# A transformer block on eight cores: the last wait of most instructions carried by the instruction itself

## The edit

Waiter gets a second method, `on`, which puts the wait into the instruction. It is used for the last wait ahead of most instructions; any waits ahead of that one stay instructions of their own. The waits on a chain's PSUM bank are carried by the chain's first matmul, those of the scores by the first matmul of a half, those of the attention round by its first matmul after the exp or the mask. Two kinds of chain, WO and BR, keep their wait instruction.

```diff
...
 
+    def on(self, inst, sem, value):
+
+        if value > self.seen.get(sem.num, 0):
+            inst.wait_op(sem, value, "sem-ge")
+            self.seen[sem.num] = value
+        return inst
+
 
...
             return buf[:, :].rearrange("p (c t) -> p c t", c=8)[:, :, t * 128:(t + 1) * 128]
+
+        def filled(key):
+            return full[bank[key]], nth[key] + 1
 
...
                                   skip_group_check=True)
+                    if c == 0 and nth[s[:4]]:
+                        w.on(mm, free[f], nth[s[:4]])
                     if c == 7:
...
                     if s.c0 == 0:
-                        if nth[key]:
+                        if nth[key] and s.kind in ("WO", "BR"):
                             w.wait_ge(free[f], nth[key])
...
                     for j in range(2):
-                        if after_exp[a, j]:
-                            w.wait_ge(expd, after_exp[a, j])
                         for k in range(2):
...
                                           start=True, stop=True, skip_group_check=True)
+                            if half == 0 and after_exp[a, j]:
+                                w.on(mm, expd, after_exp[a, j])
                         mm.then_inc(scored, 1)
...
                     for j in range(2):
-                        if last:
-                            w.wait_ge(masked, masks_before[a] + j + 1)
-                        else:
-                            w.wait_ge(expd, 2 * a + j + 1)
+                        ready = (masked, masks_before[a] + j + 1) if last else (expd, 2 * a + j + 1)
                         P = s_probs[(a % 2) * 2 + j]
...
                                               stop=last and j == 1 and half == 1, skip_group_check=True)
+                                w.on(mm, *ready)
                     mm.then_inc(attended, 1)
...
                 w.wait_ge(consts, 16 * 6)
-                psum_ready(w, key)
                 if act:
-                    e.activation(dst, psF[f], AF.Identity, bias=bias).then_inc(free[f], 1)
+                    w.on(e.activation(dst, psF[f], AF.Identity, bias=bias), *filled(key)).then_inc(free[f], 1)
                 else:
-                    e.tensor_scalar(dst, psF[f], bias, None, ALU.add).then_inc(free[f], 1)
+                    w.on(e.tensor_scalar(dst, psF[f], bias, None, ALU.add), *filled(key)).then_inc(free[f], 1)
                 return
...
             src = psF[f].rearrange("p (h l) -> p h l", l=64)
-            psum_ready(w, key)
             if act:
-                e.copy(dst, src).then_inc(free[f], 1)
+                w.on(e.copy(dst, src), *filled(key)).then_inc(free[f], 1)
             else:
-                e.tensor_copy(dst, src).then_inc(free[f], 1)
+                w.on(e.tensor_copy(dst, src), *filled(key)).then_inc(free[f], 1)
 
...
                     rc = s_rc[hd][:, :].unsqueeze(2)
-                    w.wait_ge(attended, a + 1)
-                    e.reciprocal(rc, ov[:, :, 64:65]).then_inc(recipd, 1)
+                    w.on(e.reciprocal(rc, ov[:, :, 64:65]), attended, a + 1).then_inc(recipd, 1)
                     if unit >= 2:
...
                     dst = s_combn[unit % 2][:, :].rearrange("p (t h l) -> p t h l", t=4, h=2)[:, :, hd, :]
-                    w.wait_ge(recipd, head + 1)
-                    e.tensor_tensor(dst, ov[:, :, 0:64], rc.broadcast_to([128, 4, 64]),
-                                    ALU.mult).then_inc(normed, 1)
+                    w.on(e.tensor_tensor(dst, ov[:, :, 0:64], rc.broadcast_to([128, 4, 64]), ALU.mult),
+                         recipd, head + 1).then_inc(normed, 1)
                 elif s.kind == "LS":
...
                         nstat[a] += 1
-                    w.wait_ge(stat[a], nstat[a])
-                    e.bn_aggr(s_mv[a][:, b * 2:b * 2 + 2], s_st[a][:, b * 12:b * 12 + 12]).then_inc(mean[a], 1)
+                    w.on(e.bn_aggr(s_mv[a][:, b * 2:b * 2 + 2], s_st[a][:, b * 12:b * 12 + 12]),
+                         stat[a], nstat[a]).then_inc(mean[a], 1)
                 elif s.kind == "LN":
...
                     w.wait_ge(biased, 8 * i + 2 * a + b + 1)
-                    psum_ready(w, key)
-                    e.tensor_tensor(xr, psF[bank[key]], xr, ALU.add).then_inc(free[bank[key]], 1)
+                    w.on(e.tensor_tensor(xr, psF[bank[key]], xr, ALU.add),
+                         *filled(key)).then_inc(free[bank[key]], 1)
                 elif s.kind == "SC":
...
                     w.wait_ge(consts, 16 * 6)
-                    psum_ready(w, key)
                     tk = pass_tokens(i, a)
-                    e.tensor_scalar(s_s[i][:, tk], psF[bank[key]][:, 0:tk.stop - tk.start], s_bin[:, 0:1], None,
-                                    ALU.add).then_inc(free[bank[key]], 1)
+                    w.on(e.tensor_scalar(s_s[i][:, tk], psF[bank[key]][:, 0:tk.stop - tk.start], s_bin[:, 0:1],
+                                         None, ALU.add), *filled(key)).then_inc(free[bank[key]], 1)
                 elif s.kind == "FC":
...
                         psum_ready(w, ("WO", i - 1, 3, 0))
-                    psum_ready(w, key)
                     tk = pass_tokens(i, a)
-                    e.tensor_scalar(s_g[0:64, tk], psF[bank[key]][0:64, 0:tk.stop - tk.start], s_b2[:, 0:1], None,
-                                    ALU.add).then_inc(free[bank[key]], 1)
+                    w.on(e.tensor_scalar(s_g[0:64, tk], psF[bank[key]][0:64, 0:tk.stop - tk.start], s_b2[:, 0:1],
+                                         None, ALU.add), *filled(key)).then_inc(free[bank[key]], 1)
                 elif s.kind == "BR":
...
                             w.wait_ge(attended, a - 1)
-                        w.wait_ge(scored, 2 * a + j + 1)
                         o = slot[a, j] * 1024
-                        e.activation(s_probs[(a % 2) * 2 + j][:, c0:c1], psS[:, o + c0:o + c1], AF.Exp, bias=0.0,
-                                     scale=0.125).then_inc(expd, 1)
+                        w.on(e.activation(s_probs[(a % 2) * 2 + j][:, c0:c1], psS[:, o + c0:o + c1], AF.Exp,
+                                          bias=0.0, scale=0.125), scored, 2 * a + j + 1).then_inc(expd, 1)
                 elif s.kind == "LR":
...
                         tri = s_tril[:, :].unsqueeze(1).broadcast_to([128, 2, 128])
-                        w.wait_ge(expd, 2 * a + j + 1)
-                        e.tensor_tensor(dg, dg, tri, ALU.mult).then_inc(masked, 1)
+                        w.on(e.tensor_tensor(dg, dg, tri, ALU.mult), expd, 2 * a + j + 1).then_inc(masked, 1)
                     if i == 0:
...
```

## What the kernel has to compute

```python
x = x + attn(layernorm(x))
x = x + ffn(layernorm(x))

# attn
qkv = encodings @ attn_w.T + attn_b
...
mask = jnp.arange(n)[:, None] <= jnp.arange(n)[None, :]
scores = jnp.einsum('bhki,bhqi->bhkq', k, q) / math.sqrt(HEAD)
scores = jnp.where(mask, scores, NEG_INF)
probs = jax.nn.softmax(scores, axis=2)
combined = jnp.einsum('bhkq,bhkl->bhql', probs, v)
...
return out @ out_w.T + out_b

# ffn
s = jnp.einsum('btd,dm->btm', x, Win) + bin_
h = jax.nn.relu(s[..., None] * W1 + b1)
g = jnp.einsum('btmh,mh->btm', h, W2) + b2
out = jnp.einsum('btm,md->btd', g, Wout) + bout
```

## The kernel as it stood

| what | value |
|---|---|
| time, median of 3 runs | 1924.74 us |
| time, the 3 runs | 1894.2, 2095.49, 1924.74 us |
| span of the profiled execution, and its time | 1895.0 us; of the three timed runs, 1894.2 us is the nearest |
| spans of the 8 cores | 1882.6 to 1895.0 us |
| instructions in the profile | 45386 |
| granted TensorE clock, mean of the cores | 0.971 to 0.976 |
| DMA | 196.53 MB, mean 104 GB/s |

### Its profile

One profiled execution on the slowest core, in us unless ns is written; L12 is line 12 of the kernel. 1 busy time (PEld: TensorE's weight loads), 2 busy tenths in 40 slices (PEclk: granted clock), 3 DMA queues, 4 the chain that ended last, 5 costly groups with the idle time before them and its releaser, 6 DMA issues.

```text
span 1895.0 us, 45386 instructions; the slowest of 8 cores (1882.6 to 1895.0 us)
## 1 busy us (share of the span) xinstructions
PE 1666.4 (88%) x15511; PEld 844.1 (45%) x15778; DVE 788.4 (42%) x1640; ACT 1293.0 (68%) x1738; POOL 491.6 (26%) x665
## 2 busy tenths in 40 slices
PE   3789899898899999999899999999988989988955
PEld 1334444454444445444444445444444444544522
DVE  3423345443464434344364534344254534531324
ACT  0145787788736687778846688778855678778951
POOL 0222322131142413122142413113124322213101
PEclk9989999999999999999999999999999999999976
DMA  7774454362274745244153726334245634422123
GB/s 150 137 141 112 89 127 114 77 123 49 68 168 129 126 117 110 50 129 88 42 161 81 182 62 168 55 115 96 40 119 125 159 88 126 93 66 67 22 64 111
DMA packets 332333, 196.53 MB, mean 104 GB/s; under 512 B 289039, under 2 KB 305423, under 8 KB 332112
## 3 DMA queue, kind: packets, MB, share of 16 engines
q1 hardware_dynamic: 326656, 184.64, 40.9%
q0 software_dynamic: 4656, 8.92, 3.2%
q10 hardware_dynamic: 800, 0.05, 0.0%
HBM read 85.00 MB, written 33.55 MB: 63 GB/s over the span
## 4 chain that ended last, share of the span: by engine, by line
PE 63%; DVE 9%; issue 8%; ACT 7%; DMA 5%; SPq 5%; POOL 2%; DVEq 0%; ACTq 0%; POOLq 0%
PE psS L527 19%; PE psF L527 18%; PE psS L559 13%; PE psO L583 11%; ACT s_probs L763 4%; DVE s_xln L710 3%; SPq L507 2%; ACT s_ct L777 2%; DVE s_st L696 2%; DMA s_xlnT<-s_xln 2%; DVE s_xr L724 1%; POOL s_probs L838 1%; DMA s_xr<-x 1%; DMA s_xl<-x 1%; DVE s_combn L685 1%
## 5 line engine op out<-in xcount | busy, mean ns | idle before, releaser
L763 ACT ACTIVATE s_probs<-psS 128x1024 bf16<-128x1024 f32 (+2 forms) x1280 | 1065.5, 899 | 449.7 <-PE psS L559 444.2
L838 POOL TENSOR_TENSOR s_probs<-s_probs,s_tril 128x256 bf16<-128x256 bf16 x512 | 335.3, 675 | 1297.7 <-ACT s_probs L763 1297.7
L583 PEld LDWEIGHTS psO<-s_v,s_probs 128*128 128x128 bf16 x8704 | 350.7, 98 | 210.3 <-issue 85.5
L583 PE MATMUL psO<-s_v,s_probs 128*128 128x65 bf16 x8704 | 378.2, 194 | 39.9 <-DVE s_combn L685 28.4
L559 PE MATMUL psS<-s_q,s_k 64*128 64x512 bf16 (+3 forms) x1280 | 363.4, 353 | 16.3 <-ACT s_probs L763 8.5
L559 PE MATMUL psS<-s_qx,s_k 64*128 64x512 bf16 (+3 forms) x1280 | 363.6, 353 | 15.5 <-ACT s_probs L763 14.9
L527 PE MATMUL psF<-s_xlnT,s_wqk 128*128 128x512 bf16 x910 | 243.4, 390 | 37.3 <-DMA s_xlnT<-s_xln 24.7
L527 PE MATMUL psS<-s_xlnT,s_wqk 128*128 128x512 bf16 x1010 | 257.7, 383 | 9.6 <-issue 4.6
L680 DVE RECIPROCAL s_rc<-psO 128x4 f32<-128x4 f32 x256 | 45.2, 177 | 324.3 <-PE psO L583 323.3
L527 PEld LDWEIGHTS psS<-s_xlnT,s_wqk 128*128 128x128 bf16 x1064 | 95.1, 98 | 142.2 <-issue 47.0
L527 PEld LDWEIGHTS psF<-s_xlnT,s_wqk 128*128 128x128 bf16 x984 | 86.5, 99 | 161.4 <-issue 84.6
(11 more groups left out here) (67 smaller groups left out, 1005.6 us busy)
## 6 DMA issues: line engine op xcount, KB each, us to landing
s_xr<-x SPq DMA_DIRECT2D x66, 512.0 KB, 5.8
out<-s_xr SPq DMA_DIRECT2D x64, 512.0 KB, 3.3
s_xl<-x SPq DMA_DIRECT2D x62, 512.0 KB, 5.0
s_qx<-s_q SPq DMA_DIRECT2D x256, 64.0 KB, 2.0
s_k<-s_kst SPq DMA_DIRECT2D x512, 32.0 KB, 2.0
s_wqk<-wqk_p POOLq DMA_DIRECT2D x8, 512.0 KB, 6.4
s_wv<-wv_r POOLq DMA_DIRECT2D x4, 512.0 KB, 6.8
s_ct<-s_combn SPq DMA_TRANSPOSE x128, 2.6
```

Of the source, the lines that this page charges most:

```text
L583: mm = e.matmul(psO[:, t * 65:(t + 1) * 65], P[:, o:o + 128], s_v[:, (kt * NH + h) * 65:(kt * NH + h + 1) * 65], start=first and j == 0 an ...
L763: e.activation(s_probs[(a % 2) * 2 + j][:, c0:c1], psS[:, o + c0:o + c1], AF.Exp, bias=0.0, scale=0.125).then_inc(expd, 1)
L838: e.tensor_tensor(dg, dg, tri, ALU.mult).then_inc(masked, 1)
```

## Expected

The prediction took TensorE's matmul stream as the bound, 1666.4 us of 1895.0. Some 250 handovers x 0.06 = 15 us off an undisturbed 1894 us gave about 1879 us; it predicted 1880 us, range 1842 to 1915.

## Timing with the edit

New time over old: 0.9846, so faster.

The changed kernel takes 1863.02 us (median of 4 runs), the kernel before 1909.47 us (median of 4). Some executions of either have one die at a lower clock and take up to about a tenth longer, and every ratio given here leaves them out. The ratio is 0.9846, 95% interval 0.9830 to 0.9863, which is 29 us less on 1894 us. It is less than 2%, and its interval is clear of 1.

What follows compares the result with a forecast made beforehand.

Steps and rivals of the forecast that it cites:

- TensorE's queue runs ahead, so the 158 us of wait instructions in it are hidden: TensorE's queue: 3106 wait instructions of 0.051 us, at most 158 us, almost none on the path.
- The 0.16 us issue pieces are missing records: Projection chains on TensorE: 0.16 us "issue" beside seven of eight matmuls is a missing trace record, not a waiting cost.
- About 250 handovers x 0.06 us = 15 us: Handovers to an idle engine that end a wait of the bounding engine: some 250, each 0.06 us shorter, 15 us.
- The wait instruction and the issue behind it can go; the semaphore's delay and the engine's own start stay: Reciprocal to normalisation on VectorE: of 0.03 + 0.02 + 0.04 us, 0.06 us can go.
- ScalarE's waits for scores are slack while TensorE is full: ScalarE's long waits for attention scores: claimed to be slack while TensorE is full; no separate size given.
- A matmul that carries a wait holds back its weight load, 1940 us: Rival on TensorE: weight loads delayed 0.06 us for about 1000 matmuls, 1940 us; chance of over 2% slower 0.08.
- The middle of the run: Long middle of the kernel: TensorE read as busy 414 to 416 us of each 450.

## Review

### Why the prediction held in direction and range, and why it was half the size

The main cause of the 29 us: when an engine has run dry and stands at a wait instruction, the instruction behind it starts only about 0.09 us after the release; when that instruction carries the wait itself, it starts after 0.02 us (VectorE: reciprocal after the matmuls, and normalisation after the reciprocal). VectorE makes most such handovers on the path: of the 464 wait instructions of VectorE, ScalarE and GpSimd in the chain of waits that ended last, 319 are its own, and 237 of them are gone after the change. With carried waits on VectorE alone the ratio was 0.9894 (0.9824 to 0.9964), on TensorE alone 0.9952 (0.9934 to 0.9970), on ScalarE and GpSimd alone 0.9999 (0.9975 to 1.0022), on all but TensorE 0.9875 (0.9853 to 0.9897), on all four 0.9846 (0.9830 to 0.9863). The interval of VectorE alone is wide, but its weight does not rest on that run only: all engines but TensorE bring 1.25%, and ScalarE and GpSimd bring none of it that can be measured. TensorE's own idle time agrees. The part of it that VectorE ended fell from 61 to 48 us, mean of the eight cores, with carried waits on VectorE alone, and not at all (62 us) with those on TensorE alone or on ScalarE and GpSimd alone.

The mere number of instructions does not order these gains: 2325 fewer on TensorE brought 9 us, 1984 fewer on ScalarE and GpSimd nothing, 1122 fewer on VectorE some 15 to 20 us.

- **"TensorE's queue runs ahead, so the 158 us of wait instructions in it are hidden."** Held for the wait instructions that are satisfied when the queue reaches them. With 2320 satisfied ones of 51 ns put back into the changed kernel's TensorE queue (118 us), the ratio was 0.9854 (0.9826 to 0.9883), no different from 0.9846. It did not hold for those at which TensorE stood when the release came: with carried waits on TensorE alone the kernel took 9 us less (6 to 13 us by the interval).
- **"The 0.16 us issue pieces are missing records."** Held. In a trace with all 15778 matmul records the same place reads eight matmuls in 1.83 us, where before it read 0.16 us of issue and seven in 1.67 us.
- **"About 250 handovers x 0.06 us = 15 us."** This is the step that failed in size. The mechanism was right, but the sum came to half of the 29 us. The 250 rested on no row, and all handovers had the price read from VectorE. VectorE's part alone nearly fills the sum: 237 wait instructions fewer on the chain x 0.07 us (0.09 to 0.02) = 17 us, measured 20 us by the ratio and 15 to 18 us by the four shortest executions. What was left out is chiefly the handover into TensorE, which costs 0.09 us (exp to the next scores, 0.14 to 0.05) and shows in the chain as "issue" with no wait instruction: measured 9 us. The count explains only part of those 9 us. The chain of before passes to TensorE from VectorE, ScalarE or GpSimd 135 times; 39 of these stand ahead of a head's first attention round, where the wait for the normalisation stays an instruction, and 20 at the last matmuls of the feed-forward network, which keep theirs, and in both 0.14 us stays. In the chain with TensorE's carried waits 61 handovers are short, 61 x 0.09 = 5.5 us. The other 3 or 4 us stay open, though the interval begins at 6 us.
- **"The wait instruction and the issue behind it can go; the semaphore's delay and the engine's own start stay."** Held to 0.01 us: 0.03 us were to stay on VectorE, and 0.02 us stayed. The price was 0.07 us instead of 0.06 us, the small part of the miss.
- **"ScalarE's waits for scores are slack while TensorE is full."** Held: ScalarE and GpSimd alone brought nothing that can be measured, although exp started 0.023 us after its release instead of 0.083 us. Here the count of the chain misled. It lost 110 of their wait instructions, worth 8 us, and the time stayed within 0.25%. That a second path of nearly the same length runs through VectorE, whose 300 waits stood on that chain, would explain it, but this was argued, not tried.
- **"A matmul that carries a wait holds back its weight load, 1940 us."** No such loss was seen: with carried waits on TensorE alone the kernel got 0.48% faster. The wait does stand on the weight load in the trace, for all 2325. But the load stood behind the wait before as well: at a handover from exp it started 0.10 us after the exp ended behind the wait instruction, and 0.04 us after it when it carried the wait. The 0.06 us a load of that rival rested on no row.

The middle of the run was read a little too full: TensorE was busy for 413 to 416 us of each 450, not 414 to 416. Nothing hangs on it.

The Trainium skill, "Perfetto Trace Analysis", section "Per-engine timelines", draws an instruction of VectorE or ScalarE that waits as being decoded and pushed to a hardware wait queue before its semaphore is ready, and an instruction of the sequencer alone as waiting in the sequencer, which decodes the next one only afterwards. The traces agree: behind a wait instruction of VectorE, 0.04 us pass after it has ended until the work starts, and with a carried wait the work starts 0.02 us after the release. For TensorE the section draws the same wait queue, and here 0.14 us became 0.05 us.

### What to carry to other kernels

Let the instruction carry the last wait wherever an engine can be found idle at it, first of all between two dependent instructions of one engine (reciprocal and its use, statistics and their aggregate) and on short work that another engine waits for. Expect 0.06 to 0.09 us for each handover on the path. Expect nothing on TensorE for waits that are long satisfied when the queue reaches them; for the other engines this was not tried by itself. Count such handovers in the chain, the ones into TensorE too, which show only as "issue"; and take the count as an upper bound for an engine beside which another path may be nearly as long. Where an instruction has several waits, only the last can be carried this way: look which of them ends last, for at the handovers from the normalisation to the next head's attention round it was another, and 0.14 us stayed 0.14 us.

### What the runs showed of the hardware that was not expected

- Satisfied wait instructions in TensorE's queue can be free in great number: 118 us of them in 1863 us moved nothing that could be measured, although attention matmuls follow each other there at about 30 ns.
- The price of a wait instruction is not its own duration. Where the engine stood at it, it lasted 0.02 us on VectorE and cost 0.07 us, 0.017 us on ScalarE and cost 0.06 us, 0.051 us on TensorE and cost 0.09 us.
- A wait given to a matmul stands on its weight load in the trace, for all 2325 of them.
